# Chunked cross-attention block: the attention matmuls moved to a place between the two projections of a step

### What does this kernel compute?

```python
# x, ctx: (16, 256, 2048) float32; 8 heads of 32; chunks of 64 tokens
def _chunk_attn(q, k, v, masks, W_in, b_in, W_out, b_out):     # q = k = v = ctx
    ...
    qh = proj(q, Wq, bq)
    kh = proj(k, Wk, bk)
    vh = proj(v, Wv, bv)
    scores = jnp.einsum('bnqhd,bnkhd->bnhqk', qh, kh) * scale   # within a chunk of 64
    scores = scores + jnp.where(km[:, :, None, None, :] > 0, 0.0, NEG)
    attn = jax.nn.softmax(scores, axis=-1)
    out = jnp.einsum('bnhqk,bnkhd->bnqhd', attn, vh).reshape(N, T, C)
    out = out @ W_out.T + b_out
    out = out.transpose(0, 2, 1) * masks
    return out
out = _chunk_attn(...) + x
mu = jnp.mean(out, axis=2, keepdims=True)
var = jnp.mean(jnp.square(out - mu), axis=2, keepdims=True)
return (out - mu) * jax.lax.rsqrt(var + EPS)
```

### What was edited?

The block that issues the attention matmuls, with its waits, is moved in TensorE's program from directly behind the scores to a place behind the first projection (k or q) and ahead of the second one (v or y). Nothing else is edited; the lags and the other engines' programs are the same.

```diff
                     ins.then_inc(scored, 1)
-                r = scores_of(at, 4)
-                if r is not None:
-                    q, w = r % SU, r // 2
-                    wait(pe, at, pt_lo_done, SB, r + 1)
-                    ...
-                    if r % 2 == 0:
-                        wait(pe, at, v_lo_done, SB // 2, w + 1)
-                        wait(pe, at, o_hi_done, SB // 2, w)
-                    for g in range(G):
-                        ...
-                    ins.then_inc(attended, 1)
                 r = scores_of(at, 3)
                 if r is not None:
                     ...                       # transposes
                     ins.then_inc(turned, 1)
                 ...
                 j = qk_of(at)
                 if j is not None:
                     ...                       # projection of k or q
                     if j in (1, 2):
                         turn_weights(j + 1)
+                r = scores_of(at, 4)
+                if r is not None:
+                    q, w = r % SU, r // 2
+                    wait(pe, at, pt_lo_done, SB, r + 1)
+                    ...
+                    if r % 2 == 0:
+                        wait(pe, at, v_lo_done, SB // 2, w + 1)
+                        wait(pe, at, o_hi_done, SB // 2, w)
+                    for g in range(G):
+                        ...
+                    ins.then_inc(attended, 1)
                 w = v_of(at)
                 if w is not None:
                     ...                       # projection of v
```

More of the change, by code:

```diff
@@ L707, in step @@
                     ins.then_inc(scored, 1)
-                r = scores_of(at, 4)
-                if r is not None:
-                    q, w = r % SU, r // 2
-                    wait(pe, at, pt_lo_done, SB, r + 1)
-                    if r == 0:
-                        wait(pe, at, q_lo_done, UB * G, 1)
-                    if r % 2 == 0:
-                        wait(pe, at, v_lo_done, SB // 2, w + 1)
-                        wait(pe, at, o_hi_done, SB // 2, w)
-                    for g in range(G):
[L720 to L731, removed]
-                    ins.then_inc(attended, 1)
                 r = scores_of(at, 3)
@@ L769, in step @@
                         turn_weights(j + 1)
+                r = scores_of(at, 4)
+                if r is not None:
+                    q, w = r % SU, r // 2
+                    wait(pe, at, pt_lo_done, SB, r + 1)
+                    if r == 0:
+                        wait(pe, at, q_lo_done, UB * G, 1)
+                    if r % 2 == 0:
+                        wait(pe, at, v_lo_done, SB // 2, w + 1)
+                        wait(pe, at, o_hi_done, SB // 2, w)
+                    for g in range(G):
+                        for turn in range(2):
+                            for k, (part, pt) in enumerate(((HI, pt_hi), (LO, pt_hi), (HI, pt_lo))):
+                                for quarter in range(4):
+                                    c, side, up = (quarter + turn) % 2, quarter // 2, quarter % 2
+                                    rows = slice(64 * c, 64 * c + 64)
+                                    head = slice(QUARTER * quarter, QUARTER * (quarter + 1))
+                                    pcol = (side * G + g) * P + CHUNK * up
+                                    ins = nc.tensor.matmul(
+                                        o_tile(c, g, r % 2)[head, :],
+                                        v_sb[w % VS][rows, r % 2, part, P * g + head.start:P * g + head.stop],
+                                        pt[r % 2][rows, pcol:pcol + CHUNK],
+                                        start=k == 0, stop=k == 2, tile_position=(64 * c, head.start))
+                    ins.then_inc(attended, 1)
                 w = v_of(at)
```

### What does the profiler show before the change?

One profiled execution on the slowest core, in us unless ns is written; L12 is line 12 of the kernel. 1 busy time (PEld: TensorE's weight loads), 2 busy tenths in 40 slices (PEclk: granted clock), 3 DMA queues, 4 the chain that ended last, 5 costly groups with the idle time before them and its releaser, 6 DMA issues.

```text
span 1218.5 us, 67939 instructions
## 1 busy us (share of the span) xinstructions
PE 1169.0 (96%) x30488; PEld 980.0 (80%) x30488; DVE 1097.2 (90%) x2034; ACT 798.1 (66%) x1354; POOL 767.1 (63%) x712
## 2 busy tenths in 40 slices
PE   7999999999999999999999999999999999999983
PEld 6888888888888888888888788888888788788872
DVE  4999999999999999999999899998999999998993
ACT  5656676766767666676766757666676666666654
POOL 2556766756666766756766666666666667666654
PEclk9999999999999999999999999999999999999997
DMA  4222142233324233142232323233242331422213
GB/s 122 73 90 89 47 158 89 83 123 107 101 88 142 70 118 124 47 159 89 82 124 93 112 90 103 102 107 104 84 141 65 123 125 47 157 82 91 90 55 139
DMA packets 63874, 122.86 MB, mean 101 GB/s; under 512 B 5216, under 2 KB 6240, under 8 KB 63584
## 3 DMA queue, kind: packets, MB, share of 16 engines
q1 hardware_dynamic: 63584, 118.51, 29.7%
HBM read 84.94 MB, written 33.55 MB: 97 GB/s over the span
## 4 chain that ended last, share of the span: by engine, by line
PE 94%; issue 2%; DVE 1%; ACT 1%; POOL 1%; DMA 0%; ACTq 0%; SPq 0%; DVEq 0%; POOLq 0%
PE ring_bank L668 44%; PE ring_bank L786 15%; PE t_bank L741 12%; PE o_bank L727 10%; PE s_bank L704 8%; PE s_bank L695 5%; DMA w_rows<-in_L_xattn_W_in_dram 0%; POOL z_sb L400 0%; ACT w_t L522 0%; DVE probs L579 0%; ACT w_rows L522 0%; DVE row_max L566 0%; DVE y_sb L603 0%; DVE stats L617 0%; DVE pt_lo L591 0%
## 5 line engine op out<-in xcount | busy, mean ns | idle before, releaser
L436 POOL TENSOR_TENSOR probs<-probs,row_inv 128x512 f32<-128x512 f32 x256 | 267.9, 1047 | 292.1 <-DVE row_inv L586 292.1
L479 ACT ACTIVATE pt_hi<-t_bank 128x512 f16<-128x512 f32 x256 | 152.8, 597 | 274.3 <-PE t_bank L741 274.3
L428 POOL TENSOR_TENSOR ctx_lo<-ctx_raw,ctx_hi 128x512 fp32r<-128x512 f32 x127 | 161.6, 1294 | 126.3 <-ACT ctx_hi L449 126.3
L566 DVE TENSOR_REDUCE row_max<-s_bank 128x8 f32<-128x512 f32 x256 | 176.8, 691 | 71.0 <-PE s_bank L704 65.3
L668 PE MATMUL ring_bank<-ctx_hi,w_hi 128*128 128x512 f32 x512 | 184.1, 441 | 0.1
L591 DVE TENSOR_TENSOR pt_lo<-t_bank,pt_hi 128x512 f16<-128x512 f32 x256 | 165.3, 646 | 13.3 <-ACT pt_hi L479 13.3
L400 POOL TENSOR_TENSOR z_sb<-y_sb,x_sb 128x512 f32<-128x512 f32 x128 | 163.6, 1278 | 18.2 <-DVE y_sb L603 18.2
L579 DVE TENSOR_TENSOR probs<-s_bank,row_max 128x512 f32<-128x512 f32 x256 | 174.3, 681 | 0.0
L572 DVE TENSOR_REDUCE row_sum<-probs 128x8 f32<-128x512 f32 x256 | 173.0, 676 | 0.0
L741 PE MATMUL t_bank<-ident,probs 128*128 128x128 f32 x1024 | 168.5, 287 | 1.6 <-issue 1.6
L511 ACT ACTIVATE probs<-probs 128x512 f32<-128x512 f32 x256 | 163.2, 637 | 2.6 <-DVE probs L579 2.6
(11 more groups left out here) (61 smaller groups left out, 2396.3 us busy)
## 6 DMA issues: line engine op xcount, KB each, us to landing
ctx_raw<-in_ctx_dram SPq DMA_DIRECT2D x64, 512.0 KB, 5.0
x_sb<-in_x_dram SPq DMA_DIRECT2D x64, 512.0 KB, 5.7
mask<-in_mask_Bx1x_ff_dram SPq DMA_DIRECT2D x64, 256.0 KB, 5.6
out_dram<-w_rows SPq DMA_DIRECT2D x32, 512.0 KB, 3.4
out_dram<-w_t SPq DMA_DIRECT2D x32, 512.0 KB, 3.3
w_rows<-in_L_xattn_W_in_dram SPq DMA_DIRECT2D x3, 256.0 KB, 5.1
w_rows<-in_L_xattn_W_out_dram SPq DMA_DIRECT2D x1, 256.0 KB, 5.9
b_in_col<-in_L_xattn_b_in_dram SPq DMA_DIRECT2D x1, 3.0 KB, 5.0
```

What stands on the lines that cost most here:

```text
L436: pool.tensor_tensor(p3, p3, inv, ALU.mult).then_inc(normed, 1)
L566: dve.tensor_reduce(by_row(row_max[r % 2]), s_rows(), AX.X, ALU.max).then_inc(max_done, 1)
```

### What were the times without the change?

| what | value |
|---|---|
| median of 3 runs | 1218.61 us |
| the profiled execution's own time | 1220.39 us |
| its span | 1218.5 us |
| granted TensorE clock, share of full | 0.992 |
| PE (matmul) busy | 1169.0 us, 96% |
| PE weight loads busy (overlap the matmuls) | 980.0 us, 80% |
| DVE busy | 1097.2 us, 90% |
| ACT busy | 798.1 us, 66% |
| POOL busy | 767.1 us, 63% |
| score matmul (L704), mean of one | 191 ns |
| attention matmul (L727), mean of one | 192 to 194 ns |

### What happened to the run time?

New time over old: 1.0282, so slower.

With attention between the projections the kernel takes 1253.53 us (median of 4 runs, 1251.39 to 1255.03) against 1218.66 us for the kernel before (1217.95 to 1220.68): the ratio is 1.0282, 95% interval 1.0260 to 1.0304, so 34.9 us slower. The profiled execution took 1251.39 us, with a span of 1249.5 us (1218.5 before). The granted TensorE clock was 0.994 of full (0.992 before), so the clock is no part of it.

The account below looks back on a forecast made before the run. The prediction took TensorE to bound the kernel: 1218.6 us, plus 31 for one more paid change of tile shape per step, less 5 of waits for issue, gives about 1245 us, range 1229 to 1261.

Parts of the forecast that it names:

- TensorE bounds the kernel, and the seams decide.: On TensorE: its chain of waits runs 94% of the span, so the number and cost of tile-shape changes set the time.
- One paid seam more: scores to attention and attention to transposes go, three come.: In TensorE's step: two tile-shape changes costing 0.24 us go, three costing 0.36 us come, one more paid per step.
- At 0.12 us each, 31 us.: On TensorE: each change of tile shape costs 0.12 us; one more in each of 256 steps adds about 31 us.
- Of the waits for issue 5 us come back.: At attention on TensorE: of 14.0 us waiting for issue, 5 us are saved, as the sequencer runs ahead between long matmuls.
- a hundred small matmuls in a row: At attention on TensorE: its 14.0 us of waiting for issue arise where 48 small matmuls follow 52 others.
- ScalarE's and VectorE's delay is taken up by slack.: ScalarE copies attention's result later, so VectorE gets work later every second step; VectorE's slack was expected to absorb it.

### Why was the prediction right, and where its terms were off?

The change made the kernel 34.9 us slower (1253.53 against 1218.66 us) because TensorE, which bounds it, has one change of tile shape (a seam) more in each of 256 steps. Between two matmul groups of different tile shape TensorE loses 0.09 to 0.13 us, and the first pair of a projection's full-size matmuls behind a small-tile group takes 0.10 us longer. Two runs show it. One small matmul put between the two projections, two seams more, with attention left in its old place, cost 67 us (1284.69 us); a matmul of the projections' own shape in that place was not tried. Attention put at the end of the step, with ScalarE's copies of its result at the end of ScalarE's step, gives a program with as many shape changes as the old one, and took 1219.03 us, ratio 1.0012 (0.9994 to 1.0030). The forecast was 1245 us, 1229 to 1261.

*TensorE bounds the kernel, and the seams decide.* Right. The chain of waits runs 95% over TensorE after, 94% before.

*One paid seam more: scores to attention and attention to transposes go, three come.* Right in number. Scores to transposes takes the place of two seams, and two new ones stand around attention, where two projections of one shape had met without a gap. The number type also changes at some seams; but scores and attention are both f16, and 0.12 us goes between them too.

*At 0.12 us each, 31 us.* This is the step that was mis-sized. The trace of the changed kernel has 0.12 for scores to transposes, 0.09 for first projection to attention, and 0.12 plus 0.10 for attention to second projection: 0.43 - 0.24 = 0.19 us per step. From scores to scores over two steps it is 9.38 us against 9.01, 47 us over 128 pairs. The 0.10 was missed because the prediction looked only at the gap and not at what the first matmuls behind it took. The weight loads go with it. These are rows of the changed kernel's timeline with the loads (PEld):

```profile
617.35 0.30 PEld L668 LDWEIGHTS ring_bank<-ctx_hi,w_hi 128*128 128x128 f32 x2
617.37 0.72 PE L668 MATMUL ring_bank<-ctx_hi,w_hi 128*128 128x512 f32 x2
...
618.16 0.42 PEld L668 LDWEIGHTS ring_bank<-ctx_lo,w_hi 128*128 128x128 f32 x2
618.39 0.63 PE L668 MATMUL ring_bank<-ctx_lo,w_hi 128*128 128x512 f32 x2
618.95 0.13 PEld L764 LDWEIGHTS o_bank<-pt_hi,v_sb 64*32 64x32 f16 x9 [0.36 <-issue]
618.95 0.25 PE L764 MATMUL o_bank<-pt_hi,v_sb 64*32 64x64 f16 x12
...
619.42 0.19 PEld L668 LDWEIGHTS ring_bank<-o_hi,w_hi 128*128 128x128 f32 x1
619.43 0.50 PE L668 MATMUL ring_bank<-o_hi,w_hi 128*128 128x512 f32 x1
```

This is the page's row for attention's loads in the kernel before (busy time and mean of one, then the idle time just before them and what ended most of it):

```profile
L727 PEld LDWEIGHTS o_bank<-pt_hi,v_sb 64*32 64x32 f16 x8192 | 92.4, 90 | 30.4 <-issue 14.9
```

And the same row of the changed kernel:

```profile
L764 PEld LDWEIGHTS o_bank<-pt_hi,v_sb 64*32 64x32 f16 x8192 | 90.1, 90 | 92.7 <-issue 91.5
```

Inside a projection of 512 columns a weight load starts 0.23 us ahead of its matmul (618.16 for 618.39). Across a change of shape it doesn't. At attention the loads stand idle for 0.36 us and then start together with their matmul, at 618.95; the first load of the second projection starts 0.01 us ahead of its matmul (619.42 for 619.43). On the page this is the 92.7 us of idle time before attention's loads, 0.36 x 256, against 30.4 us before, when attention's loads followed the scores'. Idle loads alone are no lost time: with attention at the end of the step and the copies at the end of ScalarE's, the same row has 71.1 us, and the time is that of the kernel before.

That the missing lead makes the first pair slow was not tried. The first projection's first pair, behind transposes of its own shape, has next to no lead either (617.35 for 617.37), and it too takes 0.56 us to the next pair, in both kernels. But there its start follows the last transpose's by 0.03 us, where transposes are 0.11 us apart, so that almost nothing is lost over the whole: a slow first pair is a cost only together with the gap ahead of it.

The Trainium skill, "TensorEngine Tiling (Array Packing)", section "Key Properties", says that "Changing tiling mode (not just tile) drains the TensorE". The traces of this case agree as far as they go: every change between 32x64, 64x32 and 128x128 tiles that was read shows its 0.09 to 0.13 us, and the two projections, of one shape, show none between them; that TensorE drains in that time they do not show. The Trainium skill, "TensorE: Matmul & The Clock Gate", section "The mechanism", lets a weight load be pulled ahead of matmuls in flight when it goes to row groups that are not in their way, or to the background weight buffer. The 0.23 us inside a projection, whose loads all go to the same 128 rows, is such a lead, and of the two conditions only the second can hold there; over a change of shape these traces show none.

*Of the waits for issue 5 us come back.* Too little, and with a reason that doesn't hold. TensorE's waits fell by 12 us (34.0 to 22.0), most of it at attention, whose waits for issue went from 14.0 to 3.3 us. The prediction put them down to a hundred small matmuls in a row (48 behind 52); but with one small matmul between the projections and attention still behind the scores, attention's waits for issue fell from 14.0 to 2.6 us. They were lower in that kernel and in the changed one, which have more seams, and back (8.8 and 7.4 us at attention and scores) with attention at the end of the step and the copies late, where the seams were as before. What sets them wasn't tried. The two errors went against each other, which is luck: 31 - 5 = 26 us was forecast, 47 - 12 = 35 us was found.

*ScalarE's and VectorE's delay is taken up by slack.* Right for this change. VectorE's waits for ScalarE's pass over k and q rose from 10 to 53 us; with ScalarE's copies of attention's result put later they fell to 7, and the time stayed at 1254.41 us. But the slack does not reach much further: with attention at the end of the step and ScalarE's program unchanged, they were 139 us and the kernel took 1277.38 us.

### What carries over to other kernels?

On a kernel that TensorE bounds, count the changes of tile shape in a period of its program before moving a block: keep groups of one shape together, and price a visit to another shape between two full-size groups at the 0.3 us found here, however small the visit. Price a seam by the gap and by the first matmuls behind it. And when a block moves later, look at the in-order engine that consumes it: whatever stands behind the consumer in that engine's program moves with it, and moving the consumer to the end of its step cost nothing here (1254.41 us against 1253.53 for the changed kernel; 1219.03 against 1277.38 with attention at the end of the step).

### What did the runs show of the hardware that was not expected?

- A single 64-column matmul on a 64x32 tile between 128x128 ones cost 0.33 us a time in the trace, about as much as a visit by a block of 48 matmuls (0.09 + 0.12 + 0.10 us) apart from the block's own work.
- The block of 48 attention matmuls pauses for about 0.08 us after 32 of them; cut into two blocks of 24 it has no such pause, so that the cut block with a second seam took 0.47 us where the whole one took 0.48.
- TensorE's waits for issue (19.2 us in all before) went down to 3.4 us in the slower kernel with one small matmul more per step, and stood at 19.1 us in the one that was as fast as before.
